# Token tiles and w_out turned by TensorE instead of by the DMA queue, biases loaded as rows, and weight loads at other places

### What does this kernel compute?

```python
x = hidden_states                       # 8 sequences of [2048, 2048]
xn = layernorm(x)
q, k, v = split(xn @ w_qkv.T + b_qkv)   # 2048 wide, one head
attn = softmax(q @ k.T / sqrt(2048)) @ v
attn = attn @ w_out.T + b_out
h = rmsnorm(xn) * rms_weight
p = softmax(h @ router_w); top two of 8, weights made to sum to 1
moe = sum_e w_dense[:, e] * (silu(h @ w_gate[e]) * (h @ w_up[e])) @ w_down[e]   # 1024 wide
sh = (silu(h @ sw_gate) * (h @ sw_up)) @ sw_down
out = x + attn + moe + sh
```

### What does the change do?

The 16 tiles of w_out and the 16 tiles of shared tokens are loaded as plain rows, turned by PE transposes against the identity into two PSUM banks, and copied to SBUF by ACT; the DMA transposes of both go. The qkv bias arrives as 48 rows of 128 and is turned by PE; the three column loads of 4-byte elements go, and those of b_out, rms_weight and the router are issued during the layer norm. The bias broadcast `bia` is issued behind the first load of wT. The w_down copies are issued at other blocks and tiles (11 and 5 in place of 9 and 7), and the four loads of expert 0 at tiles 2, 5, 8 and 12 in place of after block 63. The last gathered tile always reads its weights from slot 1, so the reload of xT into slot 0 no longer waits for it.

```diff
-STAGE_B = (33, 35, 37, 39, 41, 43, 53, 55, 57)
-STAGE_I = (2, 4, 6, 7, 8, 10, 12)
+STAGE_B = (20, 23, 26, 30, 33, 35, 37, 53, 55, 57, 59)
+STAGE_I = (1, 4, 7, 9, 11)
+FIRST_I = (2, 5, 8, 12)
...
+            def turn_wout(t, ps):
+                te.wait_ge(s_wc[t % 4], 16 * (t // 4 + 1))
+                free(t + 18, 1)
+                free(t + 18, 2)
+                for k in range(16):
+                    last = te.transpose(bank(ps, 1 + k // 8).bitcast(BF16)[:, (k % 8) * 128:(k % 8 + 1) * 128],
+                                        wor[t % 4][:, k * 128:(k + 1) * 128], idn[:, :])
+                last.then_inc(s_trw, 1)
+
+            def turn_first():
+                te.wait_ge(s_rsh[0], 16)
+                free(62, 1)
+                free(62, 2)
+                for k in range(16):
+                    last = te.transpose(bank(psA, 1 + k // 8).bitcast(BF16)[:, (k % 8) * 128:(k % 8 + 1) * 128],
+                                        rows[0][:, k * 128:(k + 1) * 128], idn[:, :])
+                    if k % 8 == 7:
+                        last.then_inc(s_trr, 1)
+
+            te.wait_ge(s_brb, 1)
+            te.transpose(psbB(3)[:, 0:48], brb[:, :], idn[0:48, 0:48]).then_inc(s_trb, 1)
...
-                    for j in range(4):
-                        te.wait_ge(s_WO[j], 16 * (n + 1))
+                    te.wait_ge(s_woT, 8 * (n + 1))
...
+                    te.wait_ge(s_bb, 2)
...
                 for m in range(4):
                     if b >= 2:
                         free(b - 2, m)
+                    if b == 1 and m == 3:
+                        te.wait_ge(s_bb, 1)
+                    if 20 <= b < 36 and m in (1, 2):
+                        te.wait_ge(s_woT, 2 * (b - 20) + m)
                     if tk is not None and m == 3:
                         te.wait_ge(s_tiny, tk)
                     for k in range(16):
                         last = te.matmul(bank(ps, m), L[:, k * 512 + m * 128:k * 512 + (m + 1) * 128],
                                          R[:, k * 512:(k + 1) * 512], start=(k == 0), stop=(k == 15))
                     last.then_inc(s_mm, 1)
+                    if m == 1 and 19 <= b < 35:
+                        turn_wout(b - 19, psB if b % 2 == 0 else psA)
+                    elif m == 1 and b == 63:
+                        turn_first()
...
-                te.wait_ge(s_rows[i % 2], 16 * ((i - TS) // 2 + 1))
-                te.wait_ge(s_yev, 4 * (i - 3) + 3)
+                if i < TS:
+                    te.wait_ge(s_rsh[i % 2], 16 * (i // 2 + 1))
+                else:
+                    te.wait_ge(s_rows[i % 2], 16 * ((i - TS) // 2 + 1))
+                if i == 1:
+                    free(63, 1)
+                    free(63, 2)
+                elif i >= 3:
+                    te.wait_ge(s_yev, 4 * (i - 3) + 3)
...
-                if i < TS:
-                    te.wait_ge(s_tok[i % 3], 16 * (i // 3 + 1))
-                else:
-                    te.wait_ge(s_tkT, 2 * (i - TS) + 2)
+                te.wait_ge(s_tkT, 2 * i + 2)
...
-                                te.wait_ge(s_ld[c], 32 * (i - TS))
+                                te.wait_ge(s_ld[c], 32 * (i - TS) - (16 if i == TL else 0))
                         for n in range(2):
                             o = (k % 8) * 1024 + n * 512
-                            if i < TS:
+                            if i < TS or i == TL:
...
-                        if TS <= i + 1 <= TL:
+                        if i + 1 <= TL:
                             turn_rows(i + 1)
...
-            ve.wait_ge(s_cst, 10 * 16)
-            ve.tensor_copy(bcolb[:, :], bcol[:, :])
-            ve.tensor_mul(bqk[:, :], bcol[:, 0:16], bcol[:, 16:32])
+            ve.wait_ge(s_cq, 3 * 16)
+            ve.tensor_copy(brb[:, :], brow[:, :])
+            ve.drain().then_inc(s_brb, 1)
+            ve.tensor_mul(bkr[:, :], brow[0:16, :], bkr[:, :])
             ve.drain()
-            ve.reduce_sum(bqs[:, :], bqk[:, :], axis=AX.X)
+            ve.reduce_sum(bqs[:, :], bkr[:, :], axis=AX.X)
             ve.drain()
             ve.tensor_copy(bqsb[:, :], bqs[:, :])
-            ve.tensor_tensor(v3(wr9, 16)[:, :, 0:8], v3(wrf, 16),
-                             wfm[:, :].unsqueeze(2).broadcast_to([128, 16, 8]), op=ALU.mult)
+            ve.wait_ge(s_trb, 1)
+            ve.tensor_copy(bcolb[:, :], psbB(3)[:, 0:48])
             ve.drain().then_inc(s_bb, 1)
+
+            def late_constants():
+                ve.wait_ge(s_cst, 6 * 16)
+                ve.tensor_tensor(v3(wr9, 16)[:, :, 0:8], v3(wrf, 16),
+                                 wfm[:, :].unsqueeze(2).broadcast_to([128, 16, 8]), op=ALU.mult)
+                ve.drain().then_inc(s_bb, 1)
...
+                if b == 10:
+                    late_constants()
...
+            def woT_copy(t):
+                ps = psB if (t + 19) % 2 == 0 else psA
+                sc.wait_ge(s_trw, t + 1)
+                for h in range(2):
+                    sc.copy(v3(woT[t // 4], 16)[:, 8 * h:8 * h + 8, (t % 4) * 128:(t % 4 + 1) * 128],
+                            bank(ps, 1 + h).bitcast(BF16).rearrange("p (k q) -> p k q", k=8)).then_inc(s_woT, 1)
+
             for b in range(48):
                 evac(b, 1)
+                if 19 <= b < 35:
+                    woT_copy(b - 19)
...
-            for b in range(48, NBK):
+            for b in range(48, NBK - 1):
                 store(b)
+            for h in range(2):
+                sc.wait_ge(s_trr, h + 1)
+                sc.copy(tokT[0][:, h * 1024:(h + 1) * 1024], bank(psA, 1 + h).bitcast(BF16)).then_inc(s_tkT, 1)
+            store(NBK - 1)
...
-                    gp.wait_ge(s_WO[t % 4], 16 * (t // 4))
+                    gp.wait_ge(s_trw, t - 3)
...
-                if 18 <= b < 28:
-                    if b == 18:
-                        gp.wait_ge(s_ht, NT)
-                    for t in range(2 * (b - 18), 2 * (b - 17)):
-                        if t < NT:
-                            load_wout(t)
+                if b == 18:
+                    gp.wait_ge(s_ht, NT)
+                    for t in range(4):
+                        load_wout(t)
+                if 20 <= b < 32:
+                    load_wout(b - 16)
...
-            gp.wait_ge(s_xs, 16 * 4)
-            for c in range(4):
-                load_gu(c, 0, i_wg[0, :, :], i_wu[0, :, :], s_e0[c])
...
-                if i == 11:
+                if i in FIRST_I:
+                    c = FIRST_I.index(i)
+                    gp.wait_ge(s_xs, 16 * 4)
+                    load_gu(c, 0, i_wg[0, :, :], i_wu[0, :, :], s_e0[c])
+                if i == TS - 2:
                     gp.wait_ge(s_six, 16)
                     gp.wait_ge(s_tab, 1)
                     gp.wait_ge(s_ho, 16 * NT)
-                    for b in range(NBK - 3, NBK):
-                        gp.wait_ge(s_st[EV[b]], st_need(b))
-                    gather(TS)
-                    gather(TS + 1)
+                if i >= TS - 2:
+                    gp.wait_ge(s_trr, 2 * i + 2)
+                    gather(i + 2)
...
+                    if i < TL - 1:
+                        chunk(i, c, 0)
                     if i < TL:
-                        chunk(i, c, 0)
...
-            for k in range(3):
-                sp.dma_start(out=bcol[:, 16 * k:16 * k + 16],
-                             in_=i_bqkv[k * D:(k + 1) * D].rearrange("(c p) -> p c", p=128)).then_inc(s_cst, 16)
-            sp.dma_start(out=boc[:, :], in_=i_bout.rearrange("(c p) -> p c", p=128)).then_inc(s_cst, 16)
-            sp.dma_start(out=wfm[:, :], in_=i_rmsw.rearrange("(c p) -> p c", p=128)).then_inc(s_cst, 16)
-            sp.dma_start(out=v3(wrf, 16), in_=i_router.rearrange("(c p) e -> p c e", p=128)).then_inc(s_cst, 16)
+            sp.dma_start(out=brow[:, :], in_=i_bqkv.rearrange("(c p) -> c p", p=128)).then_inc(s_cq, 16)
+            sp.dma_start(out=bkr[:, :], in_=i_bqkv[D:2 * D].rearrange("(c p) -> c p", p=128)).then_inc(s_cq, 16)
+            sp.dma_start(out=idn[:, :], in_=c_id).then_inc(s_cq, 16)
             sp.dma_start(out=tri[:, :], in_=c_tri).then_inc(s_cst, 16)
             sp.dma_start(out=one[:, :], in_=c_one).then_inc(s_cst, 16)
             sp.dma_start(out=tok[:, :], in_=c_tok).then_inc(s_cst, 16)
-            sp.dma_start(out=idn[:, :], in_=c_id).then_inc(s_cst, 16)
...
+                if t == 3:
+                    sp.dma_start(out=boc[:, :], in_=i_bout.rearrange("(c p) -> p c", p=128)).then_inc(s_cst, 16)
+                elif t == 4:
+                    sp.dma_start(out=wfm[:, :], in_=i_rmsw.rearrange("(c p) -> p c", p=128)).then_inc(s_cst, 16)
+                elif t == 5:
+                    sp.dma_start(out=v3(wrf, 16), in_=i_router.rearrange("(c p) e -> p c e", p=128)
+                                 ).then_inc(s_cst, 16)
...
-            for t in range(NT):
-                sp.wait_ge(s_wc[t % 4], 16 * (t // 4 + 1))
-                if t == 0:
-                    sp.wait_ge(s_mm, 4 * 16)
```

(102 more changed lines are left out.)

### What did one profiled run look like?

One profiled execution on the slowest core, in us unless ns is written; L12 is line 12 of the kernel. 1 busy time (PEld: TensorE's weight loads), 2 busy tenths in 40 slices (PEclk: granted clock), 3 DMA queues, 4 the chain that ended last, 5 costly groups with the idle time before them and its releaser, 6 DMA issues.

```text
span 2935.5 us, 37836 instructions; the slowest of 8 cores (2902.7 to 2935.5 us)
## 1 busy us (share of the span) xinstructions
PE 2619.8 (89%) x13515; PEld 1215.9 (41%) x13515; DVE 659.6 (22%) x1082; ACT 372.8 (13%) x424; POOL 557.4 (19%) x556
## 2 busy tenths in 40 slices
PE   5699999599669999499999889998899997999999
PEld 1244444244324444244444344444444443444444
DVE  0235410113001221021211111111111211454455
ACT  0144510000000000000011111111111111000000
POOL 1000000002110000000024344444444441110110
PEclk8799999899779999699999999999999998999999
DMA  9697899979989778889757886776887328877876
GB/s 128 134 222 191 222 164 114 137 124 123 89 139 228 156 111 148 124 120 127 134 134 149 196 204 145 181 159 160 209 208 148 130 80 277 253 221 224 243 216 208
DMA packets 339513, 490.21 MB, mean 167 GB/s; under 512 B 222592, under 2 KB 263696, under 8 KB 319632
## 3 DMA queue, kind: packets, MB, share of 16 engines
q0 software_dynamic: 130384, 243.08, 45.1%
q1 hardware_dynamic: 161824, 128.31, 24.8%
q10 hardware_dynamic: 47136, 116.41, 13.2%
HBM read 1763.57 MB, written 158.38 MB: 655 GB/s over the span
## 4 chain that ended last, share of the span: by engine, by line
PE 65%; DMA 19%; another core or an unknown queue 7%; SPq 6%; issue 1%; POOL 1%; ACT 0%; DVE 0%; ACTq 0%; DVEq 0%; POOLq 0%
PE psA L439 20%; PE psA L376 10%; PE psB L376 10%; PE psB L473 9%; PE psB L511 8%; PE psA L497 7%; DMA gc<-w_gate,gidx 7%; DMA gc<-w_up,gidx 4%; SPq L1170 3%; DMA ysh_d<-yb 3%; DMA woT<-wor 2%; DMA dn<-wd_d,didx 1%; DMA wor<-w_out 1%; DMA wT<-W_d 1%
## 5 line engine op out<-in xcount | busy, mean ns | idle before, releaser
L439 PE MATMUL psA<-gc,tokT 128*128 (+1 forms) x3520 | 807.4, 387 | 111.0 <-DMA gc<-w_gate,gidx 48.9
L439 PEld LDWEIGHTS psA<-gc,tokT 128*128 128x128 bf16 x3520 | 347.3, 99 | 540.1 <-issue 162.7
L473 PE MATMUL psB<-dn,hT 128*128 128x512 bf16 x1760 | 390.8, 380 | 8.4 <-DMA dn<-wd_d,didx 8.4
L767 DVE TENSOR_TENSOR hb<-sil,psA 128x512 bf16<-128x512 bf16 x110 | 70.7, 683 | 889.6 <-PE psA L439 889.6
L473 PEld LDWEIGHTS psB<-dn,hT 128*128 128x128 bf16 x1760 | 172.5, 98 | 217.9 <-issue 11.4
L497 PE MATMUL psA<-xT,tokT 128*128 128x512 bf16 x1024 | 227.8, 384 | 7.3 <-DMA xT<-xT_d 7.3
L511 PE MATMUL psB<-vv,PT 128*128 128x512 bf16 x1024 | 223.5, 379 | 0.0
L775 DVE COPY yb<-psB 128x512 f32<-128x512 f32 x220 | 151.5, 691 | 249.2 <-PE psB L473 195.6
L930 ACT ACTIVATE sil<-psA 128x512 bf16<-128x512 f32 x110 | 59.7, 594 | 1144.0 <-PE psA L439 1074.0
L1067 POOL DMA_INDIRECT gc<-w_gate,gidx x152 | 150.3, 989 | 205.9 <-PE psA L439 174.4
L1067 POOL DMA_INDIRECT gc<-w_up,gidx x152 | 150.3, 989 | 180.4 <-PE psA L439 152.0
(11 more groups left out here) (161 smaller groups left out, 1620.4 us busy)
## 6 DMA issues: line engine op xcount, KB each, us to landing
y_d<-yb ACTq DMA_DIRECT2D x78, 512.0 KB
wd_d<-w_down POOLq DMA_DIRECT2D x16, 2048.0 KB, 40.6
xch<-x SPq DMA_DIRECT2D x16, 1024.0 KB, 7.2
ysh_d<-yb ACTq DMA_DIRECT2D x32, 512.0 KB
pre<-x SPq DMA_DIRECT2D x16, 1024.0 KB, 6.7
ysh<-ysh_d SPq DMA_DIRECT2D x16, 1024.0 KB, 7.9
out<-pre ACTq DMA_DIRECT2D x64, 256.0 KB, 9.5
lu<-w_qkv POOLq DMA_DIRECT2D x7, 2048.0 KB, 40.9
```

What stands on the lines that cost most here:

```text
L439: last = te.matmul(bank(psA, 2 * part + n), tokT[i % 3][:, k * 128:(k + 1) * 128], w, start=(k == 0), stop=(k == 15))
L473: last = te.matmul(bank(psB, c), hT[i % 2][:, k * 128:(k + 1) * 128], dn[:, o:o + 512], start=(k == 0), stop=(k == 7))
L767: ve.tensor_mul(hb[i % 2][:, n * 512:(n + 1) * 512], sil[:, n * 512:(n + 1) * 512], bank(psA, 2 + n)).then_inc(s_h, 1)
```

### What were the times without the change?

| | |
|---|---|
| time, median of 3 runs | 2930.94 us (2903.35 to 2961.28) |
| profiled execution, its own time | 2937.1 us |
| span of its slowest core (the others 2902.7 to 2919.5) | 2935.5 us |
| PE busy | 2619.8 us, 89% of the span, 13515 instructions |
| DVE, ACT, POOL busy | 659.6, 372.8, 557.4 us |
| w_out tiles by DMA transpose (`woT<-wor`), 16 | 24.3 us each from issue to landing (median) |
| shared tokens by DMA transpose (`tokT<-htp_d`), 16 | 24.3 us each |
| w_down copies (`wd_d<-w_down`), 16 of 2048 KB | 40.6 us each |

### What did the forecast say?

PE was taken to bound the kernel where fed. Waits of 155.4 us plus most of 7.3 us, less 28.5 us of turns, leave 134 us; some 25 us come back, so about 109 us gained: 2822 us, range 2770 to 2880.

### What happened to the run time?

Change in run time: -3.0%.

The changed kernel takes 2831.34 us (median of 4 runs, 2817.7 to 2843.36), beside 2925.36 us for the kernel before (4 runs). The ratio is 0.9702, with a 95% interval of 0.9622 to 0.9781. The means behind the ratio are 2918.0 and 2830.9 us, a gain of 87 us; the medians give 94 us.

A forecast was written before the change was run, and what follows sets the result against it.

The forecast's parts named there:

- The constants at the start: Up to 1500 us: PE stood 29.3 us for an evacuation that DVE held until the constants had landed; counted as gain.
- w_out, 30.4 us of waiting against 14.2 us of turns: PE stood 30.4 us for the transposed w_out, counted as gain; its PE transposes cost 0.89 us per turned tile.
- lu, 23.2 us: PE stood 23.2 us for lu, whose load shared its queue with w_down copies; counted as gain.
- wT, 28.5 us: PE stood 28.5 us for wT, whose load stood behind the bias round trip; counted as gain.
- The shared tokens, 44.0 us against 14.2 us of turns: PE stood 44.0 us for the transposed shared tokens, counted as gain; their PE transposes cost 0.89 us per turned tile.
- The last tile, 7.3 us: Before the scores: the fixed place of the last tile should free most of 7.3 us more.
- What comes back: Some 25 us lost again: start weights, column loads in the layer norm's queue (perhaps 10 us), block 48's evacuation, crowded stores.

### Why was the prediction right in sum, and which of its steps missed?

The forecast was 2822 us (2770 to 2880), 109 us less than before; the measured median was 2831 us, 94 us less. The main cause is the load on the DMA engines. The DMA transposes kept them busy for little data; turning tiles on TensorE freed them, and the freed time let the stores of y (the shared experts' result) land in time and let the w_down copies move out of the way of lu (the w_v tiles, from w_qkv) and wT (the product of w_out and w_v, read back from DRAM). With the shared tokens alone put back to DMA transposes, the time from tile 0 to the first product with V grew from 1331 to 1395 us. With w_out alone put back, and the copies left in the same blocks, blocks 16 to 32 grew from 252 to 321 us. With the copies alone put back to their old places, blocks 32 to 48 grew from 240 to 272 us. The packets show the load: each tile that the DMA transposed moved in 2048 packets of 256 bytes, and without these 32 tiles such packets took 105 us of all 16 engines in place of 388. Whether the small packets or the transposing itself costs this time, no run separates.

Point by point:

- **The constants at the start, 29.3 us of waiting: right.** Block 3 starts at 87.7 us instead of 115.8 (median over cores). With the old loads put back it started at 108.7. The trace shows what went: five loads of single columns stood in SP's queue before, and the queue needed 79 us to get to the identity matrix, which DVE waited for. The Trainium skill, in "DMA: Bandwidth & Descriptors", section "Rules for kernel authors", says that a strided last dimension lowers to one descriptor per element and should be rearranged to be contiguous. The packet records agree: this queue's packets of 4 bytes fell from 16,032 to 9,104 on core 0, and the three bias loads that went had 6144 elements of 4 bytes.

- **w_out, 30.4 us of waiting against 14.2 us of turns: missed in size.** The sum took the wait of the slowest core for that of all. Six of the eight cores had no such wait, and one of them ended only 16 us before the slowest. Blocks 16 to 32 took 271.8 us on the slowest core before but 253.9 us at the median core, and 251.6 us after: 2 us for the part at the median core, not 16. Its real worth lies elsewhere. With w_out alone put back to DMA transposes, and four w_down copies now in the same blocks, this stretch took 320.8 us and the kernel 2903 us. The turns on PE made room for the copies.

- **lu, 23.2 us, and wT, 28.5 us: right in size, half wrong in reason.** Blocks 32 to 48 fell from 296.0 to 239.9 us. The prediction put wT down to its place in the queue behind the bias, which is written to DRAM and read back. With that order put back, the stretch took 240.8 us: the order is worth nothing once the copies have moved, because the write then landed in 12.9 us instead of 58.2. With the copies at their old places and the new order the stretch took 271.5 us, and the write 37.9 to 64.2 us, though no DMA transpose of w_out or tokens was left. So the copies made it slow. With the copies moved, the old order gives 55 of the 56 us of this stretch as well; the new order is worth at most some 24 us, and only while the copies stand there.

- **The shared tokens, 44.0 us against 14.2 us of turns: right in sign, too small in size.** Put back alone they cost 64 us in this stage in the profiled executions, and some 38 us by the ratios of the timed ones (0.9832 and 0.9702), not 30. The single wait for tokT, the turned tokens, was not the whole price. With the DMA transposes put back PE stood for tokT 0.4 us at most; it stood for evacuations, behind stores of y that landed late, for 95.2 us on the slowest core and 45 to 62 us on six of the others. The row with the longest wait named the transfer that was late in that execution, while the cost was the load on all of them: a DMA share of 1.00 at 138 GB/s before, 0.59 at 133 GB/s after. The clock came on top, 0.92 granted before and 1.00 after, because PE stood still less.

- **The last tile, 7.3 us: the wait is gone** from the changed kernel's rows, but it was not tried alone.

- **What comes back: 8 us in the layer norm, and 14 us from block 48 to tile 0** (251.5 us, 237.5 before). The prediction named both, and had the first right by luck. It expected some 10 us because the loads of b_out, rms_weight and the router would hold SP's queue in the layer norm, as one had held it for 15.38 us. Blocks 3 to 16 took 203.6 us with them there and 195.7 us with the old start, but on all eight cores they held SP for only 0.5 to 2.9 us each. The 15.38 us were no price of that load: it stood behind three bias loads just issued, and a table of plain rows behind it in the same queue took 16.57 us as well. What makes the 8 us stays open. The 14 us are the save of xT: issued earlier, that stretch took 230.5 us, but a wait of 22 to 40 us for lu appeared in the stage before it.

The median stages of the two profiled executions add to a gain of 129 us, while the timed gain is 94 us by the medians and 87 us by the ratio. A part of the difference is in how they are taken. The stages leave out two cores at a lower clock, and the metric is the slowest core: in each of the four timed executions of the changed kernel the slowest core was one of a pair, both of whose cores had a mean granted clock at least 0.01 under the highest of the eight (0.013 to 0.022 for the slowest core). The rest lies between executions.

### What carries over to other kernels?

When several waits on different transfers stand in one kernel whose DMA share is near 1.00, price the load and not the waits one by one: look for transfers that keep the engines busy at a low GB/s, and ask what else gets free when they go. Parts that share such a load do not add: put back one at a time they cost 69 us (w_out), 64 us (tokens), 32 us (places) and 21 us (start) in their stages, 186 us of a gain of 129. Read a wait on every core before it enters a sum; 30 us on the slowest core was absent on six of eight. Before a queue is reordered, ask whether the slow item in it is slow by its place or by its neighbours; the same holds for how long one issue held its queue.

### What did the runs show of the hardware?

- A tile of 128x2048 bf16 turned by the DMA queue took 24.3 us to land in the kernel before (median of the slowest core; 19.0 to 27.7 us for w_out over the cores), and 34.0 us with w_down copies beside it (26.7 to 34.7 us). The same tile as plain rows landed in 8.1 us and took 0.89 us of PE. The 28.5 us that the turns cost PE show for the most part in its busy time: core 1, whose matmul records are all there, was busy 2606.4 us before and 2629.6 us in the changed kernel, at mean granted clocks of 0.949 and 0.973.
- In the kernel before, the load of b_out (8 KB in elements of 4 bytes) held SP's queue for 15.38 us behind three loads of the same kind; in the changed kernel, issued between loads of x, it held it for 0.78 us (core 0 of both).
- On cores 2 and 3 of the changed kernel's profiled execution the granted clock was 0.81 for some 150 us, from block 3 to block 12, between the two usual levels, with PE busy throughout; cores 0 and 1 had 0.97 and 0.96 from 105 to 235 us, busy 123 and 126 of the 130 us. It cost 3.0 us a block. The Trainium skill, in "TensorE: Matmul & The Clock Gate", section "Seeing it yourself", describes a limiter that takes a whole die to 13/16 of the clock once three of its cores run dense matmuls. The level agrees with our 0.81. The extent does not: here two cores of a die had it while the two others, nearly as busy, did not. In four other kernels with the same start no core had it in this stretch (0.96 to 0.99). What starts it stays open, and so does whether a stand of PE ahead of it would prevent it.
